# Talking-heads attention: the turning product in two row halves of the array, and two score chunks in one exponential

**Profile.** How to read it: one execution, slowest core, us unless ns; L and a number is a source line. 1 busy time by engine, 2 the same in 40 slices (tenths; PEclk the granted TensorE clock), 3 DMA queues, 4 the chain that set the end, 5 groups by cost and what they waited for, 6 DMA issues and landing times.

```text
span 9694.6 us, 313551 instructions
## 1 busy us (share of the span) xinstructions
PE 9236.8 (95%) x108908; PEld 6001.4 (62%) x108908; DVE 8340.1 (86%) x16365; ACT 7502.2 (77%) x16768; POOL 5343.7 (55%) x7909
## 2 busy tenths in 40 slices
PE   8999999997899999999789999999978999999997
PEld 4666666665566666666556666666655666666665
DVE  7898988896799898889679889888967988888896
ACT  5888888885588888888568888888856888888884
POOL 5555555553555555555355555555625555555552
PEclk9999999999999999999899999999989999999998
DMA  0000000001000000000100000000020000000002
GB/s 28 6 8 7 7 6 7 8 7 64 20 7 7 7 8 6 8 7 7 64 19 6 7 7 8 7 7 7 8 68 14 6 7 7 8 7 7 7 8 71
DMA packets 100705, 138.44 MB, mean 14 GB/s; under 512 B 8064, under 2 KB 90624, under 8 KB 96768
## 3 DMA queue, kind: packets, MB, share of 16 engines
q1 hardware_dynamic: 99072, 117.57, 3.6%
HBM read 75.60 MB, written 41.94 MB: 12 GB/s over the span
## 4 chain that ended last, share of the span: by engine, by line
PE 76%; DVE 13%; issue 6%; ACT 2%; SPq 1%; DMA 1%; POOL 1%; DVEq 0%; ACTq 0%; POOLq 0%
PE psS L1163 44%; PE psP L1182 8%; PE psP L1184 7%; PE psP L1183 7%; PE psO L1197 5%; DVE mx L781 4%; DVE big L800 3%; DVE pl L831 2%; PE psO L1208 1%; ACT pr L584 1%; PE psS L1137 1%; PE psS L1306 1%; PE psS L1335 1%; PE psO L1223 1%; DVE top L785 1%
## 5 line engine op out<-in xcount | busy, mean ns | idle before, releaser
L593 ACT ACTIVATE big<-psP 128x512 f16<-128x512 f32 x4096 | 2442.8, 599 | 1468.6 <-PE psP L1184 1163.2
L781 DVE TENSOR_REDUCE mx<-psS 128x1 f32<-128x512 f32 x4096 | 2750.3, 680 | 458.0 <-PE psS L1163 442.5
L800 DVE SCALAR_TENSOR_TENSOR big<-psP,big 128x512 f16<-128x512 f32 x4096 | 2667.7, 678 | 335.4 <-ACT big L593 331.6
L1182 PE MATMUL psP<-rh,ph 128*128 128x128 f16 x16384 | 2878.5, 219 | 47.6 <-DVE big L800 31.1
L1183 PE MATMUL psP<-rl,ph 128*128 128x128 f16 x16384 | 2875.2, 219 | 0.0
L1184 PE MATMUL psP<-rh,pl 128*128 128x128 f16 x16384 | 2875.0, 219 | 0.0
L584 ACT ACTIVATE pr<-psS,nmax 128x512 f32<-128x512 f32 x4096 | 2775.8, 694 | 103.7 <-DVE nmax L792 103.7
L1163 PE MATMUL psS<-KH,AH 128*128 128x512 f16 x8192 | 2449.9, 381 | 133.1 <-POOL AL L435 75.8
L508 POOL TENSOR_TENSOR rl<-rp,rh 128x128 f16<-128x128 f32 x1024 | 873.6, 853 | 3088.8 <-issue 1758.8
L1163 PE MATMUL psS<-KH,AL 128*128 128x512 f16 x8192 | 2443.4, 380 | 0.0
L1163 PE MATMUL psS<-KL,AH 128*128 128x512 f16 x8192 | 2443.4, 380 | 0.0
(11 more groups left out here) (136 smaller groups left out, 6516.6 us busy)
## 6 DMA issues: line engine op xcount, KB each, us to landing
ph<-in_xT SPq DMA_DIRECT2D x16, 512.0 KB, 4.2
xr<-in_x SPq DMA_DIRECT2D x64, 128.0 KB, 2.1
d_x<-x SPq DMA_DIRECT2D x64, 128.0 KB, 1.7
d_xn<-xn SPq DMA_DIRECT2D x64, 128.0 KB, 1.7
d_lg<-lg SPq DMA_DIRECT2D x64, 128.0 KB, 1.7
d_ct<-cT SPq DMA_DIRECT2D x64, 128.0 KB, 1.7
Q<-in_w SPq DMA_DIRECT2D x8, 1024.0 KB, 12.4
out<-V SPq DMA_DIRECT2D x16, 512.0 KB, 3.3
```

The lines of the kernel that those rows point to most:

```text
L593: a.activation(PT[:, c * JC:(c + 1) * JC, :, 0, i0:i0 + QI], psP[:, c % 2, :].rearrange("p (j g i) -> p j g i", j=JC, g=H), ACT.Copy, scal ...
L781: v.tensor_reduce(mx[:, t % 2, c:c + 1], psS[:, bank(t, c), :], X, ALU.max).then_inc(s_mx, 1)
L800: v.scalar_tensor_tensor(out=PT[:, js, :, 1, i0:i0 + QI], in0=psP[:, c % 2, :].rearrange("p (j g i) -> p j g i", j=JC, g=H), scalar=MDROP, ...
L1182: pe.matmul(o_, ph[:, t % 2, cs], rh[:, t % 4, :], start=True, stop=False)
```

**Timings so far.**

- median of 3 executions: 9693.99 us
- profiled execution, its own time: 9696.6 us
- its span in the profile: 9694.6 us
- TensorE busy (PE): 9236.8 us, 95%
- VectorE busy (DVE): 8340.1 us, 86%
- ScalarE busy (ACT): 7502.2 us, 77%
- GpSimd busy (POOL): 5343.7 us, 55%
- chain that ended last: PE, DVE, issue, ACT: 76%, 13%, 6%, 2%
- in it, psS L1163 (scores): 44%
- in it, psP L1182, L1184, L1183 (turning): 8%, 7%, 7%
- exponential of a chunk (L584): 694 ns, and 213 ns for reading the accumulator

**Task.**

```python
# q, k, v: (4, 16 heads, 2048, 16), q and k with rotary embedding
logits = jnp.einsum('bhid,bhjd->bhij', q, k) * SCALE
logits = jnp.einsum('bhij,gh->bgij', logits, Wpre)
attn = jax.nn.softmax(logits, axis=-1)
attn = jnp.einsum('bhij,gh->bgij', attn, Wpost)
out = jnp.einsum('bhij,bhjd->bhid', attn, v)
out = out.transpose(0, 2, 1, 3).reshape(b, n, DIM)
x = _layernorm(x + out @ Wout.T + bout)
x = _layernorm(x + ffn(x))          # soft mixture of 16 experts
```

**Change tried.** The rows of a tile are reordered: partitions 0 to 63 hold the first four queries of all 16 heads, and 64 to 127 the other four. The turning matrix is zero between different queries, so it becomes two blocks of 64 by 64. Each turning matmul of 128 rows and 128 columns is replaced by two of 64 rows and 64 columns, one in each row half of the array (`tile_position`), one into each bank of `psP`; the stationary operand is still 128 wide. A turning group now covers 1024 keys and fills both banks, so there are two groups of 48 matmuls in place of four of 12, and each begins when both banks are free. GpSimd's folding of Wpre becomes two instructions. The exponentials of the third and fourth chunk become one of 1024 columns, so there are three in place of four. In the output product's slots its first two pieces follow the first turning group.

```diff
-EXPS = (1, 2, 3, 0)
+EXPS = ((1, 2), (2, 4), (0, 1))
+NE = len(EXPS)
...
-        rh = sb("rh", [P, 4, P], F16)
-        rl = sb("rl", [P, 4, P], F16)
-        rt = sb("rt", [P, P])
+        rh = sb("rh", [P, 4, HP], F16)
+        rl = sb("rl", [P, 4, HP], F16)
+        rt = sb("rt", [P, HP])
...
+                    for h in range(2):
+                        i0 = it * (TI * QI) + (t * QI + h * HQ)
+                        v = at[:, :, h * HP:(h + 1) * HP].rearrange("p k (g i) -> p k g i", g=H)
+                        apart(g)
+                        g.tensor_tensor(v, Q[:, :, bass.ds(i0, HQ)].unsqueeze(2).broadcast_to([P, KT, H, HQ]),
+                                        wpre_q[:, :].unsqueeze(1).unsqueeze(3).broadcast_to([P, KT, H, HQ]),
+                                        ALU.mult).then_inc(s_A, 1)
...
-                    a.activation(pr[:, t % 2, cs], psS[:, bank(t, c), :], ACT.Exp, bias=nmax[:, t % 2:t % 2 + 1],
-                                 scale=SSCALE, accum_out=sums[:, t % 2, c:c + 1]).then_inc(s_exp, 1)
+                    s0 = bank(t, c0)
+                    a.activation(pr[:, t % 2, cs], psS[:, s0:s0 + c1 - c0, :].rearrange("p c n -> p (c n)"), ACT.Exp,
+                                 bias=nmax[:, t % 2:t % 2 + 1], scale=SSCALE,
+                                 accum_out=sums[:, t % 2, n:n + 1]).then_inc(s_exp, 1)
...
-                    a.wait_ge(s_D, T * NC + c + 1 + 1)
+                    hf, ih = c // 2, c % 2
+                    a.wait_ge(s_D, T * 2 + hf + 1 + 1)
...
-                    i0 = (t % TG) * QI
-                    a.activation(PT[:, c * JC:(c + 1) * JC, :, 0, i0:i0 + QI],
-                                 psP[:, c % 2, :].rearrange("p (j g i) -> p j g i", j=JC, g=H),
+                    i0 = (t % TG) * QI + ih * HQ
+                    a.activation(PT[:, hf * JH:(hf + 1) * JH, :, 0, i0:i0 + HQ],
+                                 psP[:, ih, :].rearrange("p (j g i) -> p j g i", j=JH, g=H),
                                  ACT.Copy, scale=MDROP).then_inc(s_mh, 1)
...
                     if live:
-                        exps(T, t, 1, early)
+                        exps(T, t, 0, early)
                     mixed(2, 3)
                     if live:
+                        exps(T, t, 1, early)
                         exps(T, t, 2, early)
-                        exps(T, t, 3, early)
-                        exps(T, t, 0, early)
                     mixed(1, 0)
...
-                        last = 0 if c == 0 else EXPS.index(c) + 1
-                        pe.wait_ge(s_exp, (T - 1) * NC + last + 1)
+                        last = (0, 1, 2, 2)[c]
+                        pe.wait_ge(s_exp, (T - 1) * NE + last + 1)
...
-                def turn(T, t, c, fresh):
-
-                    if c == 0:
+                def turn(T, t, hf, fresh):
+
+                    if hf == 0:
                         pe.wait_ge(s_rl, T + 1 + 1)
                         pe.wait_ge(s_pl, T * 2 + 1 + 1)
-                    if c == 2:
+                    else:
                         pe.wait_ge(s_pl, T * 2 + 2 + 1)
-                    if c == LC:
                         pe.wait_ge(s_plg, T + 1 + 1)
                     if not fresh:
-                        pe.wait_ge(s_ml, T * NC + c - 2 + 1 + 1)
-                    for j in range(JC):
-                        cs = slice((c * JC + j) * P, (c * JC + j + 1) * P)
-                        o_ = psP[:, c % 2, j * P:(j + 1) * P]
-                        pe.matmul(o_, ph[:, t % 2, cs], rh[:, t % 4, :], start=True, stop=False)
-                        pe.matmul(o_, ph[:, t % 2, cs], rl[:, t % 4, :], start=False, stop=False)
-                        mm = pe.matmul(o_, pl[:, t % 2, cs], rh[:, t % 4, :], start=False, stop=True)
+                        pe.wait_ge(s_ml, T * NC + 2 * hf + 1)
+                    for j in range(JH):
+                        cs = slice((hf * JH + j) * P, (hf * JH + j + 1) * P)
+                        for n, (p_, r_) in enumerate(((ph, rh), (ph, rl), (pl, rh))):
+                            for ih in range(2):
+                                rows = slice(ih * HP, (ih + 1) * HP)
+                                mm = pe.matmul(psP[:, ih, j * HP:(j + 1) * HP], p_[rows, t % 2, cs],
+                                               r_[rows, t % 4, :], start=n == 0, stop=n == 2,
+                                               tile_position=(ih * HP, 0))
                     mm.then_inc(s_D, 1)
...
-                    pieces(0)
-                    if two:
-                        turn(T - 2, t_2, 1, fresh)
-                    pieces(1)
+                    pieces(0, 1)
...
                     if two:
-                        turn(T - 2, t_2, 2, False)
+                        turn(T - 2, t_2, 1, False)
                     pieces(3)
...
-                    if two:
-                        turn(T - 2, t_2, 3, False)
```

More of the change, by code:

```diff
@@ L39 @@
 QI = P // H
+HQ = QI // 2
+HP = P // 2
 TI = 16
@@ L48 @@
 JC = JT // NC
+JH = JT // 2
 LC = 3
@@ L128, in seq_layer @@
         nmax = sb("nmax", [P, 2])
-        sums = sb("sums", [P, 2, NC])
+        sums = sb("sums", [P, 2, NE])
         tot = sb("tot", [P, 1])
         rec = sb("rec", [P, 2])
-        rp = sb("rp", [P, P])
+        rp = sb("rp", [P, HP])
         ot = sb("ot", [P, GQ, P])
@@ L275, in seq_layer @@
         block = ctx.enter_context(nc.Block())
-        CONSTS = [(wpre_s[:, :], wpre), (wpost_s[:, :], wpost), (imask_s[:, :], imask), (bqk_s[:, :], bqk),
+        wpost_2 = wpost.rearrange("(p two) g -> p two g", two=2)[:, 0, :]
+        imask_2 = imask.rearrange("(p two) i -> p two i", two=2)[:, 0, :]
+        CONSTS = [(wpre_s[:, :], wpre), (wpost_s[0:HP, :], wpost_2), (wpost_s[HP:P, :], wpost_2),
+                  (imask_s[0:HP, :], imask_2), (imask_s[HP:P, :], imask_2), (bqk_s[:, :], bqk),
                   (bv_s[:, :], bv), (wout_s[:, :, :], wout), (bout_s[:, :], bout),
@@ L362, in _ @@
                 sp.wait_ge(s_F, (b + 1) * (2 * NIT * NC) + NC)
-                sp.wait_ge(s_A, tiles * 3 + 1)
+                sp.wait_ge(s_A, tiles * 4 + 1)
                 sp.wait_ge(s_st, (b + 1) * (64 * NIT) - 64 + 1)
@@ L418, in mixq @@
                         g.wait_ge(s_S, T * NC - (TG - 1) * NC)
[L419 to L424, removed]
+                    g.wait_ge(s_A, T * 4 + 1)
+                    for h in range(2):
[5 more added lines that the diff above has]
+                                        ALU.mult).then_inc(s_A, 1)
                 def mixq_high(it, t):
                     T = (b * NIT + it) * TI + t
-                    g.wait_ge(s_A, T * 3 + 1 + 1)
+                    g.wait_ge(s_A, T * 4 + 2 + 1)
                     apart(g)
@@ L433, in mixq_low @@
                     T = (b * NIT + it) * TI + t
-                    g.wait_ge(s_A, T * 3 + 2 + 1)
+                    g.wait_ge(s_A, T * 4 + 3 + 1)
                     g.tensor_tensor(AL[:, t % TG, :, :], at[:, :, :], AH[:, t % TG, :, :],
@@ L490, in low @@
                     if not early:
-                        g.wait_ge(s_D, (T - 1) * NC + 1)
+                        g.wait_ge(s_D, (T - 1) * 2 + 1)
                     g.tensor_tensor(pl[:, t % 2, NL:N], pr[:, t % 2, NL:N], ph[:, t % 2, NL:N],
@@ L506, in post_low @@
                     if not early:
-                        g.wait_ge(s_D, (T - 3) * NC + 1)
+                        g.wait_ge(s_D, (T - 3) * 2 + 1)
                     g.tensor_tensor(rl[:, t % 4, :], rp[:, :], rh[:, t % 4, :], ALU.subtract).then_inc(s_rl, 1)
@@ L574, in _, with exps @@
                 barrier(a, b * MEET + 2)
-                def exps(T, t, c, early):
-                    cs = slice(c * CW, (c + 1) * CW)
-                    if c == EXPS[0]:
+                def exps(T, t, n, early):
+                    c0, c1 = EXPS[n]
+                    cs = slice(c0 * CW, c1 * CW)
+                    if n == 0:
                         a.wait_ge(s_mx, T * 6 + 6 + 1)
@@ L583, in exps @@
                             a.wait_ge(s_plg, T - 1 + 1)
-                    a.activation(pr[:, t % 2, cs], psS[:, bank(t, c), :], ACT.Exp, bias=nmax[:, t % 2:t % 2 + 1],
-                                 scale=SSCALE, accum_out=sums[:, t % 2, c:c + 1]).then_inc(s_exp, 1)
+                    s0 = bank(t, c0)
+                    a.activation(pr[:, t % 2, cs], psS[:, s0:s0 + c1 - c0, :].rearrange("p c n -> p (c n)"), ACT.Exp,
+                                 bias=nmax[:, t % 2:t % 2 + 1], scale=SSCALE,
+                                 accum_out=sums[:, t % 2, n:n + 1]).then_inc(s_exp, 1)
                 def mixed_high(T, t, c, Gd):
-                    a.wait_ge(s_D, T * NC + c + 1 + 1)
+                    hf, ih = c // 2, c % 2
+                    a.wait_ge(s_D, T * 2 + hf + 1 + 1)
                     if t % TG == 0:
-                        a.wait_ge(s_F, Gd * NC + c + 1)
-                    i0 = (t % TG) * QI
-                    a.activation(PT[:, c * JC:(c + 1) * JC, :, 0, i0:i0 + QI],
```

(37 more changed lines are left out.)

**Forecast.** TensorE was taken to bound the loop at 8.77 us a tile; about 0.9 us of relief, some 0.4 us lost to coupling and VectorE's floor near 8.0 gave about 8.4 us, 380 us less in all: 9310 us, range 9110 to 9540.

**Effect.** Faster: a run takes 2.5% less time than it did.

| | before | after |
|---|---|---|
| median | 9695.18 us (9693.55 to 9700.03, 4 runs) | 9453.34 us (9450.1 to 9468.79, 4 runs) |
| ratio to before | 1 | 0.9753, 95% interval 0.9736 to 0.977 |
| profiled execution, its own time | 9696.6 us | 9468.79 us |
| TensorE busy | 9236.8 us, 95% | 8530.5 us, 90% |
| VectorE busy | 8340.1 us, 86% | 8133.6 us, 86% |

The kernel became 242 us faster. 380 us were forecast.

The account below looks back on a forecast made before the run.

Parts of the forecast that it names:

- the relief: Turning product on TensorE: from 2.68 us a tile to 1.8, about 0.9 us a tile less, 900 us over 1024 tiles.
- the pace of the output product's four column blocks: 64 matmuls of 128 columns took 1.01 us, read as streaming at a quarter each plus about 0.26 us entering and leaving.
- The slower way out: Turning halves not overlapping: 2.67 us a tile again plus 0.5 us of switching, about 10200 us; slower had chance 0.10.
- TensorE sets the pace in the loop: Attention loop: TensorE 987.04 of 1000 us busy against VectorE's 888.82, a tile taking 8.77 us.
- The loss to coupling: Turning banks written together, ScalarE's first copy waiting for a whole group ahead of exponentials: some 0.4 us a tile lost.
- That VectorE's work is left as it was: VectorE in the loop: the change takes nothing from its 7.8 us a tile; its own floor is near 8.0 us.
- Shortens ScalarE, which does not bind: Exponentials on ScalarE: joining two shortens its work, but it is not the limit; no gain was counted.

**Why the prediction was right in sign and range, and where its steps missed.**

**The main cause.** The turning matmuls of the two row halves run side by side. A pair of 64-column matmuls, one in each half, starts every 29 ns, 14.4 ns a matmul, and a group takes 0.91 us with about 0.10 us of entry and as much of exit, where it took 1.34. TensorE is relieved of 0.86 us a tile, 880 us in all. With the same matmuls ordered one half after the other, a matmul every 29 ns, the kernel took 10401 us; interleaved it takes 9453, against 9695 before. The forecast had put the relief at 0.9 us from the pace of the output product's four column blocks, and that step held. By the Trainium skill, "TensorEngine Tiling (Array Packing)", Key Properties, tiles work independently and a change of tiling mode drains the engine. The trace agrees with both, by the 14.4 ns against 29 and by the 0.10 us at each end of a group.

**The slower way out.** The forecast named matmuls that do not overlap as the way to a slower kernel, at about 10200 us. The halves do overlap, so it did not come; forced by order of issue it gave 10401 us. Of the 706 us above the kernel before, 350 are TensorE's (a group took 1.51 us, 0.17 more than before; the forecast had 500 us for this), and the others are waits that it had not priced.

**TensorE sets the pace in the loop.** This step of the forecast held in most tiles and missed in a quarter of them. With the maxima shortened in the kernel before, 1.05 us a tile off VectorE, the kernel fell by only 66 us. But the 987 of 1000 us busy on which the step rested are an average over unlike tiles, and in them a matmul of 219 ns, the next of which starts 56 ns later, also covers short stalls. Counted by slot (a turn of the loop is 16 slots of one tile each, with the output product in slots 2 and 10), VectorE had at most 0.06 us of gap in slots 6 to 9 of 16 before the change: there it already set the pace, and those slots gained 0.3 us of 32. With the shortened maxima the same slots fell to 7.86 us, TensorE's own sum.

**The loss to coupling.** This is the term that was mis-sized. The forecast named 0.4 us a tile, which would leave 0.5 us, about 510 us of gain; its 380 us come from a tile of 8.4 us, 0.37 less, so in effect it took 0.53 us of loss, of which 0.13 has no term. Measured are 8.75 to 8.53 us a tile, so 0.64 of the 0.86 us were lost, and the gain over the whole kernel is 242 us. The trace shows where: TensorE stands still for 0.63 us a tile, against 0.04 before the change: 0.43 us before a score chunk, for the exponential that frees its bank, and 0.20 us before a turning group, for VectorE's low copies of the group before. The direction was right, both in VectorE's sum just behind TensorE's and in the whole group that must be copied out first; in the sizes:
- Where no output and little row work stands, a tile takes 7.3 to 7.5 us with VectorE nearly without a gap. In the changed kernel, moving ScalarE's first copy of the turning banks behind its first exponential made VectorE's low part 0.42 us longer, and the kernel went to 9771 us, with fewer gaps on VectorE than in any other run.
- It is not VectorE alone. With the maxima taken over half of the scores, 1.05 us a tile off VectorE, the changed kernel fell only to 9263 us and stood at 7.38 us in its plain slots (5, 7 and 8): 7.0 us of TensorE and 0.36 us in which its second score chunk waited for an exponential that stands behind the copy of a whole turning group. With the halves one after the other slots 1, 5 and 13, plain ones too, stood at 8.52 to 8.57 us, 8.20 of TensorE and 0.32 to 0.37 more, while VectorE had gaps of 0.6 to 1.0 us. With short maxima and the copy moved behind the exponential, this wait was gone, but the turning groups waited 0.39 us a tile for VectorE's copies of both banks, where they had waited 0.10, and the plain slots stayed at 7.34 to 7.40 us. Whether handing over one bank at a time would get below that stays open.
- The output slots and those after them, four of 16, took 40.2 us before and 40.4 after. TensorE's 3.4 us less went into gaps, since VectorE and ScalarE wait while the output product runs and then have their tile's work still to do. Putting the output ahead of the turning gave back 0.8 us of it; what holds the rest was not tested.

That VectorE's work is left as it was missed slightly and to the good: it does 7.6 us a tile in place of 7.8.

**The joined exponential.** "Shortens ScalarE, which does not bind" held for the kernel before (alone: ratio 1.001) and missed for the changed one. The row halves alone, with four exponentials a tile, took 9541.73 us, with the joined exponential 9453.34: a third of the gain, 0.8% by the ratios, comes from an instruction worth nothing by itself. Without it the time stands 2 us above the top of the forecast's range, 9540 us. That the range held is owed to a term that the forecast had put at nothing, and that part is luck.

**What to carry to other kernels.**

A contraction that is block-diagonal can go through two row halves of the array at twice the pace (14.4 ns a matmul of 64 columns against 29), less about 0.2 us a group for entry and exit, if neighbouring matmuls alternate between the halves (here each half wrote a bank of its own); order is what makes or loses it. Before pricing such a gain, count the period slot by slot and look where the next engine has no gap already: the busy share of the leading engine does not show it. Ask also what becomes coarser in the hand-overs: a group that fills both banks has to wait for the copies of both. A change that is worth nothing alone should be tried again when the limit has moved.

**What the runs showed that was not expected.**

VectorE's subtraction of two SBUF operands, 1.23 us, took 2.06 us when it began 0.17 us after a GpSimd subtraction of 1.16 us, and 1657 ns in the mean once a mere reordering on ScalarE made the two meet. It was 822 times of 1024 that it began inside GpSimd's, and its duration rose one for one with what was left of that. By the Trainium skill, "SBUF — State Buffer", section "SBUF: two separate sides", a VectorE instruction with two SBUF inputs and a GpSimd instruction share a port pair that is held for a whole instruction, and the other one blocks. The trace agrees: the extra 0.83 us is close to the 0.99 us that GpSimd's instruction still had to run. The reordering made the changed kernel 3% slower, and VectorE's 0.42 us a tile, 430 us over 1024 tiles, is more than the 318 us lost. So an early release of an engine that nobody waits for can cost more than it brings.
